# Attention stage of a transformer block: queries and keys projected once and crossed by DMA, row maxima copied by ScalarE and spread by DMA

## The chip, the cores and the metric

The kernel runs on one core of one Trainium2 chip. The metric is the device time of one execution in microseconds, the median of several runs. TensorE is called PE below, VectorE DVE, ScalarE ACT, GpSimd POOL and SyncE SP.

## The reference, cut to what matters

```python
xn = layernorm(x)                                   # x: 16 sequences x 512 x 256
h  = layernorm(xn) * ln_scale + ln_bias
q  = (h @ w_down_q.T)  @ w_up_q.T                   # 16 heads of 64
k  = (h @ w_down_kv.T) @ w_up_k.T
v  = (h @ w_down_kv.T) @ w_up_v.T
q, k = rope(q), rope(k)                             # e*cos - o*sin, e*sin + o*cos, interleaved
attn = softmax(q k^T / 8)
y1 = (attn @ v) @ w_out.T + xn
y2 = ffn with balanced routing of 8192 rows to 8 experts, 1024 each (order from 8 rounds of top-k)
out = x + y1 + y2
```

The softmax subtracts each query's row maximum. Queries and keys are computed to full float32 accuracy with matmuls that take rounded operands: an operand is split in a rounded part and a rest, and the products that matter are added.

## The kernel before

Three stages follow one another: layer norm and routing scores (to about 140 us of the profile), attention (to about 2940 us), and the experts. The change is in the second and in the weights that the first prepares.

Attention goes through 16 sequences and in each through 8 pairs of heads. One body per pair is emitted for each engine, and a hardware loop takes two sequences per turn; the last two are unrolled. Every engine's order is written out by hand, and semaphores tie them. The body of pair g on PE (from L562) does this:

- scores of pair g for key tiles 0 and 1 (L503), then a mix of four steps of row maxima for pair g+1 (`maxima`, L483, two matmuls of 128x512 into the two banks of the one tile `at_maxima`), the scores of key tiles 2 and 3, and four projections for pair g+2 (`project`, L471, three matmuls each into the one bank `at_mixed`): qA, qB, kA, kB. A is the projection, B is the projection with the columns of each rope couple swapped, made from a second, swapped copy of the weights.
- in 13 of the 16 bodies of two sequences a `total` for the routing (L538) between kA and the last maxima step,
- the transpose of the collected maxima (`maxima_rows`, L499),
- probabilities times values, with the denominators in between (L518, L529), 24 matmul records in all.

Scores 0 and 1 of the next pair follow. In the fifth and sixth body of a sequence the next sequence's transposes and latents stand behind the maxima rows. After the eighth body come the output projection (L553) and the values (L463) of the next sequence.

DVE (from L908) does routing steps; the rests of the keys (`k_rest`, L857) and of half the queries; the transpose of the denominators (L888); then reduce 0, qA times cosine, the reciprocals, reduce 1, the normalisation of the output (L906), qB times sine, reduce 2, kA times cosine, take the total, reduce 3, kB times sine. Last it spreads the 8 rows of maxima over a block diagonal of 8 x 1024 with the mask `own` (`row_maxima`, L881, line L884), and routing steps follow. The matmul of reduce j+1 may start only when reduce j has read the tile `at_maxima`.

POOL adds A and B to queries and keys (L993, L1000), adds halves of the probabilities (L1007) and makes one rest (L988). ACT rounds queries and keys, eight copies of 64x512 per pair (L653, L667), and takes the exponentials (L673). Two of the query copies and the two copies of L670 move a half to the other 64 partitions. SP (L403) only loads and stores the residual rows.

The query rows of each pair have 8 more rows for the maxima (`MROWS`), against 8 rows of ones on the side of the keys, so that the second scores matmul (L514) contracts 72 rows.

## Time and profile before

| | us |
|---|---|
| median of 3 runs | 3391.04 |
| lowest, highest | 3381.88, 3404.98 |
| the profiled execution, device time | 3401.81 |
| its span, first to last instruction | 3400.0 |
| mean granted PE clock, as a share of 2.4 GHz | 0.954 |

The profile is of one execution; its span leaves out 1.8 us around it. Times in rows are from the start of the span.

### The profile page before, as it was taken

How to read it: one execution, taken by the hardware profiler on the slowest of the kernel's cores; microseconds unless marked ns; L12 is line 12 of the kernel's file. 1: busy time of each engine (PE TensorE's matmuls, PEld its weight loads, DVE VectorE, ACT ScalarE, POOL GpSimd, SP SyncE). 2: the span in 40 equal slices, each digit the busy share in tenths (PEclk: the TensorE clock that was granted, in tenths of full speed). 3: DMA queues.
4: the chain of work that ended last, by engine and by line, in shares of the span. 5: the costliest groups of instructions: out<-in, count | busy, mean ns of one | idle time of the engine just before them, and what ended most of it. 6: DMA issues, size and time to landing. Idle time of an engine off the chain costs nothing. (4 is left out here: it accounts for less than half of the span.)

```text
span 3400.0 us, 40779 instructions
## 1 busy us (share of the span) xinstructions
PE 2886.4 (85%) x12466; PEld 1801.7 (53%) x12466; DVE 2308.9 (68%) x3526; ACT 1463.6 (43%) x1959; POOL 1518.0 (45%) x945
## 2 busy tenths in 40 slices
PE   4578888888888888888888888888888998598887
PEld 1244545454545454545454545454545454477777
DVE  4468686868686858685868586868686757265665
ACT  3445454535454545454535354545444544122322
POOL 2135353435353535343535343535343757444543
PEclk8789999999999999999999999999999999799999
DMA  6300000000000000000000000000000000323231
GB/s 229 136 1 7 13 7 14 7 13 7 14 7 13 7 14 7 13 7 14 7 13 7 14 7 13 7 14 7 13 7 13 7 13 1 96 83 108 82 109 38
DMA packets 77829, 100.81 MB, mean 30 GB/s; under 512 B 16689, under 2 KB 60593, under 8 KB 77361
## 3 DMA queue, kind: packets, MB, share of 16 engines
q1 hardware_dynamic: 67248, 72.97, 6.6%
q0 software_dynamic: 10368, 25.21, 2.3%
q8 instruction: 109, 1.79, 0.2%
q14 instruction: 104, 0.84, 0.1%
HBM read 64.57 MB, written 33.59 MB: 29 GB/s over the span
## 5 line engine op out<-in xcount | busy, mean ns | idle before, releaser
L1012 POOL TENSOR_TENSOR at_halves<-at_probs 128x1024 f32<-128x1024 f32 x256 | 608.4, 2377 | 546.6 <-ACT at_probs L678 393.6
L678 ACT ACTIVATE at_probs<-at_ring 128x1024 f32<-128x1024 f32 x512 | 511.8, 1023 | 645.1 <-PE at_ring L514 645.1
L870 DVE TENSOR_REDUCE at_mx<-at_maxima 128x2 f32<-128x1024 f32 x512 | 618.8, 1209 | 110.8 <-PE at_maxima L496 110.6
L524 PE MATMUL at_out<-at_probs,at_V 128*64 128x512 f32 x2048 | 507.3, 618 | 0.0
L496 PE MATMUL at_maxima<-at_kA,at_qC 128*128 128x512 f32 x1024 | 374.7, 448 | 155.8 <-DVE at_mx L870 127.8
L513 PE MATMUL at_ring<-at_qC,at_kA 128*128 128x512 f32 x1024 | 430.3, 420 | 0.8 <-ACT at_V L688 0.3
L514 PE MATMUL at_ring<-at_qD,at_kB 72*128 72x512 f32 x1024 | 414.1, 404 | 0.0
L991 POOL TENSOR_TENSOR at_qD<-at_qr,at_qC 64x512 fp32r<-64x512 f32 x128 | 184.6, 1442 | 461.6 <-ACT at_kA L665 461.4
L861 DVE TENSOR_TENSOR at_kA<-at_kr,at_kA 64x512 fp32r<-64x512 f32 x256 | 193.1, 754 | 245.4 <-ACT at_kA L665 227.2
L496 PEld LDWEIGHTS at_maxima<-at_kA,at_qC 128*128 128x128 f32 x1024 | 171.4, 198 | 294.4 <-DVE at_mx L870 165.3
L998 POOL TENSOR_TENSOR at_qr<-at_rot 128x512 f32<-128x512 f32 x128 | 164.2, 1283 | 285.7 <-DVE at_rot L878 285.7
L513 PEld LDWEIGHTS at_ring<-at_qC,at_kA 128*128 128x128 f32 x1024 | 201.0, 196 | 146.2 <-issue 96.8
L524 PEld LDWEIGHTS at_out<-at_probs,at_V 128*64 128x64 f32 x2048 | 139.8, 141 | 250.6 <-issue 233.5
L665 ACT CAST at_kA<-at_kr 64x512 fp32r<-64x512 f32 x256 | 157.9, 617 | 264.8 <-POOL at_kr L1005 262.8
L1253 PE MATMUL ff_ps_o<-ff_w,ff_hh 128*128 128x256 f32 x1536 | 210.3, 288 | 39.8 <-DVE ff_hh L1331 39.8
L534 PE MATMUL at_mixed<-at_halves,ones 128*64 128x512 f32 x1024 | 241.6, 592 | 0.0
L688 ACT COPY at_V<-at_ring 128x1024 f32<-128x1024 f32 x64 | 64.9, 1014 | 388.7 <-PE at_ring L438 388.7
L1253 PEld LDWEIGHTS ff_ps_o<-ff_w,ff_hh 128*128 128x128 f32 x1536 | 201.8, 192 | 55.8 <-DVE ff_hh L1331 48.0
L557 PE MATMUL at_maxima<-at_wo,at_oT 128*128 128x256 f32 x1024 | 225.3, 381 | 0.0
L514 PEld LDWEIGHTS at_ring<-at_qD,at_kB 72*128 72x128 f32 x1024 | 200.3, 196 | 41.1
L878 DVE TENSOR_TENSOR at_rot<-at_mixed,at_cos 128x512 f32<-128x512 f32 x256 | 177.0, 691 | 55.7 <-PE at_mixed L438 50.1
L557 PEld LDWEIGHTS at_maxima<-at_wo,at_oT 128*128 128x128 f32 x1024 | 193.2, 190 | 38.6 <-issue 13.0
(165 smaller groups left out, 4836.2 us busy)
## 6 DMA issues: line engine op xcount, KB each, us to landing
rows_scratch<-ln_zb SPq DMA_DIRECT2D x16, 1024.0 KB, 8.6
at_zr<-rows_scratch SPq DMA_DIRECT2D x32, 512.0 KB, 3.4
ff_raw<-in_w SPq DMA_DIRECT2D x16, 1024.0 KB, 8.2
ln_x<-in_x SPq DMA_DIRECT2D x16, 512.0 KB, 3.4
rows_scratch<-at_zr SPq DMA_DIRECT2D x16, 512.0 KB, 3.1
raw_wq<-in_wq SPq DMA_DIRECT2D x1, 1024.0 KB
raw_wk<-in_wk SPq DMA_DIRECT2D x1, 1024.0 KB
at_wo<-in_woT SPq DMA_DIRECT2D x1, 1024.0 KB
```

The costliest lines, as they stand in the source:

```text
L496: last = T.matmul(mb[:, i], qC[:, par, head, q * P:(q + 1) * P], kA[:, par, head], start=True, stop=True)
L513: T.matmul(slot[:, head], kA[:, par, head, keys], qC[:, par, head], start=True, stop=False)
L514: last = T.matmul(slot[:, head], kB[0:DH + MROWS, par, head, keys], qD[0:DH + MROWS, par, head], start=False, stop=True)
L524: last = T.matmul(po[head * DH:(head + 1) * DH], V[:, kt, h * DH:(h + 1) * DH], probs[:, p % 2, kt, head], start=(kt == 0), stop=(kt == TQ ...
L534: last = T.matmul(xb[head * DH:(head + 1) * DH], t["ones"][:, 0:DH], halves[:, half, head], start=(half == 0), stop=(half == 1))
L557: last = T.matmul(mb[:, q // 2, (q % 2) * D:(q % 2 + 1) * D], oT[:, p, q * P:(q + 1) * P], wo[:, p], start=(p == 0 and q % 2 == 0), stop=( ...
L678: A.activation(probs[:, p % 2, kt], ring[ring_local(b, "S", p, kt) % 2][:], ACT.Exp, scale=SCALE).then_inc(ring_read, 1)
L861: V_.tensor_tensor(kA[o, par, head], kr[s], kA[s, par, head].bitcast(F32), ALU.subtract).then_inc(alo_ready, 1)
L870: V_.tensor_reduce(mx[:, 2 * j:2 * j + 2], mb[:], AX.X, ALU.max, negate=True).then_inc(m_read, 1)
L991: G.tensor_tensor(qD[0:DH, p % 2, 0], qr[0:DH], qC[0:DH, p % 2, 0].bitcast(F32), ALU.subtract).then_inc(qlo_ready, 1)
L1012: G.tensor_tensor(halves[:, half], probs[:, p % 2, 2 * half], probs[:, p % 2, 2 * half + 1], ALU.add).then_inc(halves_added, 1)
L1253: last = T.matmul(acc(q), xx, ww, start=(f == 0 and m == 0 and q % 2 == 0), stop=(f == NF - 1 and m == 2), skip_group_check=True)
```

## The change

Queries and keys are projected once each (two projections per pair, no swapped weights). One DVE instruction multiplies a projection by cosine and by sine into two rows of `rot` (1024 elements out, the projection read twice by a broadcast). SP moves the sine half to the neighbouring partition of each couple with two DMAs of 64 partitions each (128 KB), into `crossed`. POOL adds `rot` and `crossed`. ACT rounds each half once (four copies per pair instead of eight); SP makes the second copies by DMA, a query and a key copy of 128 KB per head. The maxima, after their transpose, are copied by ACT from PSUM (8x128) and spread by one DMA into one row of 1024; the second scores matmul contracts 65 rows. The mask, the block diagonal and the second weight copies go. On PE the order of scores, maxima and projections changes, and SP takes nine DMAs per pair in an order of its own.

```diff
-        ("wq", [P, 2, 2, H * DH], F32R), ("wk", [P, 2, 2, H * DH], F32R),
+        ("wq", [P, 2, H * DH], F32R), ("wk", [P, 2, H * DH], F32R),
...
+            def cross(n, what, g):
+                w, done, summed = (0, q_crossed, qr_ready) if what == "q" else (1, k_crossed, kr_ready)
+                sp.wait_ge(x_read, n + 1)
+                if not (isinstance(g, int) and g == 0):
+                    sp.wait_ge(summed, g)
+                sp.dma_start(crossed[0::2, w], rot[1::2, w, 1]).then_inc(done, 16)
+                sp.dma_start(crossed[1::2, w], rot[0::2, w, 1]).then_inc(done, 16)
+            def stack(g, p, head):
+                if not (isinstance(g, int) and g == 0):
+                    sp.wait_ge(q_stacked[head], 16 * g)
+                    sp.wait_ge(k_stacked[head], 16 * g)
+                sp.wait_ge(hi_ready, 2 * g + head + 1)
+                sp.dma_start(qC[o, par, head].bitcast(F32), qC[s, par, head].bitcast(F32)).then_inc(q_stacked[head], 16)
+                sp.dma_start(kB[0:DH, par, head].bitcast(F32), kA[s, par, head].bitcast(F32)).then_inc(k_stacked[head], 16)
+            def spread_maxima(g, p):
+                sp.wait_ge(m_copied, g + 1)
+                sp.dma_start(qD[DH:DH + 1, p % 2].rearrange("o h (t n) -> o (h t) n", t=TQ).bitcast(F32),
+                             mrows[:].bitcast(F32)).then_inc(m_rows, 16)
...
             def body(i, odd, last_two):      # SP
+                for p in range(PAIRS):
+                        for head in range(2):
+                            stack(g + 1, p + 1, head)
+                        for what in ("q", "k"):
+                            cross(x_at(xs, (what, p + 2)), what, g + 2)
+                        spread_maxima(g + 1, p + 1)
+                    if p == 0:
+                        sp.wait_ge(res_stored, 16 * b + STORED0)
+                        load_z(b + 1)
+                    if p == 5:
+                        sp.dma_start(zr[:], t["rows_by_seq"][b][:, :, D:2 * D]).then_inc(res_loaded, 16)
...
             def maxima(g, p, j, b=None):     # PE
                 if j == 0 and p:
-                    pe.wait_ge(m_rows, g)
+                    pe.wait_ge(m_copied, g)
                 if j % 2 == 0:
                     pe.wait_ge(alo_ready, 2 * g + head + 1)
+                    pe.wait_ge(q_stacked[head], 16 * (g + 1))
...
             def scores(b, g, p, kt):         # PE
                 if kt == 0:
-                    pe.wait_ge(m_rows, g + 1)
+                    pe.wait_ge(m_rows, 16 * (g + 1))
                     pe.wait_ge(qlo_ready, 2 * g + 2)
-                    pe.wait_ge(kb_ready, g + 1)
+                    for head in range(2):
+                        pe.wait_ge(k_stacked[head], 16 * (g + 1))
...
                     scores(b, g, p, 0)       # PE body
                     scores(b, g, p, 1)
                     mxs(0)
-                    proj("qA")
+                    proj("q")
+                    scores(b, g, p, 2)
                     mxs(1)
-                    scores(b, g, p, 2)
-                    proj("qB")
+                    proj("k")
+                    scores(b, g, p, 3)
                     mxs(2)
-                    scores(b, g, p, 3)
-                    proj("kA")
                     if ("total", p) in X[xs[1]]:
                         total(xs, i, p)
                     mxs(3)
-                    proj("kB")
                     if nxt:
                         maxima_rows(g + 1)
...
+            def maxima_copied(g):            # ACT, behind the exponentials of the body
+                act.wait_ge(mt_full, g + 1)
+                    act.wait_ge(m_rows, 16 * g)
+                A.copy(mrows[:], mb[0:MROWS, 0, 0:P]).then_inc(m_copied, 1)
...
             def rotate(n, what, g):          # DVE
-                V_.tensor_tensor(rot[:, (0 if q else 2) + (what[1] == "B")], xb[:], (sin if what[1] == "B" else cos)[:],
+                V_.tensor_tensor(rot[:, 0 if what == "q" else 1], xb[:].unsqueeze(1).broadcast_to([P, 2, S]), turns[:],
                                  ALU.mult).then_inc(x_read, 1)
...
                     red(0)                   # DVE body
-                    turn("qA")
+                    turn("q")
                     if p:
                         reciprocals(xs, g - 1, p - 1)
                     red(1)
+                    turn("k")
                     if p:
                         normalise(b, last, g - 1, p - 1)
-                    turn("qB")
                     red(2)
-                    turn("kA")
                     if ("total", p) in X[xs[1]]:
                         take_total(xs, p)
                     red(3)
-                    turn("kB")
-                    if nxt:
-                        row_maxima(g + 1, p + 1)
                     route_second(i, xs, last_two, PAIRS * odd + p)
...
             def sum_q(g):                    # POOL; sum_k alike
+                pool.wait_ge(q_crossed, 32 * (g + 1))
+                G.tensor_tensor(qr[:], rot[:, 0, 0], crossed[:, 0], ALU.add).then_inc(qr_ready, 1)
```

## Rows read from the trace of the kernel before

**Rows 1.** Windows: from, to, length, busy us (instructions) of PE, PEld, DVE, ACT, POOL, granted clock, DMA share, GB/s
```profile
1612.01:1629.74 17.73, 15.31 (x63) 8.32 (x63) 15.75 (x25) 8.95 (x12) 8.57 (x5) 1.00 0.00 0
1534.06:1550.60 16.54, 15.14 (x61) 8.12 (x61) 12.48 (x17) 7.72 (x10) 9.02 (x6) 1.00 0.00 0
1621.00:1630.00 9.00, 6.64 (x28) 4.43 (x28) 7.79 (x12) 3.29 (x4) 5.92 (x3) 1.00 0.00 1
1629.74:1637.00 7.26, 7.25 (x32) 3.16 (x33) 6.75 (x13) 4.20 (x7) 2.53 (x2) 1.00 0.01 2
```

**Rows 2.** Timeline of DVE: start, length, engine, line, operation, in one body with a total
```profile
1620.17 1.22 DVE L870 TENSOR_REDUCE at_mx<-at_maxima 128x2 f32<-128x1024 f32 x1 [0.26 <-PE at_maxima L496]
1621.42 0.69 DVE L878 TENSOR_TENSOR at_rot<-at_mixed,at_cos 128x512 f32<-128x512 f32 x1
...
1622.95 1.19 DVE L870 TENSOR_REDUCE at_mx<-at_maxima 128x2 f32<-128x1024 f32 x1
...
1624.65 0.67 DVE L878 TENSOR_TENSOR at_rot<-at_mixed,at_sin 128x512 f32<-128x512 f32 x1
1625.25 1.21 DVE L870 TENSOR_REDUCE at_mx<-at_maxima 128x2 f32<-128x1024 f32 x1
1626.66 0.69 DVE L878 TENSOR_TENSOR at_rot<-at_mixed,at_cos 128x512 f32<-128x512 f32 x1 [0.20 <-PE at_mixed L438]
...
1628.46 1.22 DVE L870 TENSOR_REDUCE at_mx<-at_maxima 128x2 f32<-128x1024 f32 x1 [0.40 <-PE at_maxima L496]
```

**Rows 3.** Timeline of PE in the same body: first and last maxima step, transpose of the maxima
```profile
1619.50 0.63 PE L496 MATMUL at_maxima<-at_kA,at_qC 128*128 128x512 f32 x2
...
1627.72 0.71 PE L496 MATMUL at_maxima<-at_kA,at_qC 128*128 128x512 f32 x2
...
1629.74 0.27 PE L501 MATMUL at_maxima<-ident,at_mx 128*8 128x128 f32 x1 [0.61 <-DVE at_mx L870]
```

**Rows 4.** Timeline of DVE and PE in a body without a total: reduce 0, transpose
```profile
1542.21 1.23 DVE L870 TENSOR_REDUCE at_mx<-at_maxima 128x2 f32<-128x1024 f32 x1 [1.56 <-PE at_maxima L496]
...
1550.60 0.27 PE L501 MATMUL at_maxima<-ident,at_mx 128*8 128x128 f32 x1 [0.19 <-DVE at_mx L870]
```

**Rows 5.** Groups of instructions by line, 500 to 2500 us
```profile
L954 DVE TENSOR_TENSOR at_zr<-at_zr,at_maxima 128x1024 f32<-128x1024 f32 x12 | 14.7, 1222 | 148.7 <-PE at_maxima L557 148.7
```

**Rows 6.** Windows in which the granted clock is half, and those ahead of them
```profile
591.90:595.30 3.40, 1.94 (x10) 1.25 (x10) 2.38 (x4) 1.58 (x3) 2.57 (x2) 1.00 0.03 7
595.50:598.70 3.20, 3.20 (x10) 0.81 (x8) 3.00 (x8) 1.68 (x3) 2.29 (x2) 0.50 0.00 0
595.06:614.50 19.44, 16.89 (x64) 8.81 (x64) 15.75 (x25) 8.95 (x12) 8.58 (x5) 0.91 0.00 0
1578.50:1581.90 3.40, 1.65 (x6) 0.86 (x5) 1.31 (x3) 3.30 (x6) 1.79 (x1) 0.99 0.02 8
1581.90:1588.60 6.70, 4.84 (x11) 3.80 (x12) 4.32 (x6) 3.47 (x4) 2.36 (x1) 0.50 0.00 0
```

**Rows 7.** Timeline of PE and DVE in the second body of a sequence
```profile
1601.07 0.63 PE L496 MATMUL at_maxima<-at_kA,at_qC 128*128 128x512 f32 x2
...
1602.47 1.18 DVE L870 TENSOR_REDUCE at_mx<-at_maxima 128x2 f32<-128x1024 f32 x1
```

**Rows 8.** Timeline of ACT, DVE and PE in the first body of a sequence
```profile
1578.73 0.62 ACT L665 CAST at_kA<-at_kr 64x512 fp32r<-64x512 f32 x1
...
1582.49 1.22 DVE L870 TENSOR_REDUCE at_mx<-at_maxima 128x2 f32<-128x1024 f32 x1
...
1593.58 0.27 PE L501 MATMUL at_maxima<-ident,at_mx 128*8 128x128 f32 x1 [0.63 <-DVE at_mx L870]
```

**Rows 9.** DMA issues: KB each, median us from issue to landing
```profile
at_zr<-rows_scratch SPq DMA_DIRECT2D x32, 512.0 KB, 3.4
...
ident<-in_ident SPq DMA_DIRECT2D x1, 64.0 KB, 1.9
```

**Rows 10.** Timeline of DVE at the end of the first stage
```profile
122.88 2.28 DVE L138 TENSOR_TENSOR at_wq<-raw_wq,at_wq 128x2048 fp32r<-128x2048 f32 x1
```

More of the change, by code:

```diff
@@ L71, in layer_norm_stage @@
             (t["wo"][:], a["woT"].rearrange("(h p) d -> p h d", p=P)),
-            (t["cos"][:], a["cos"]), (t["sin"][:], a["sin"]), (t["own"][:], a["own_tile"]),
+            (t["turns"][:, 0], a["cos"]), (t["turns"][:, 1], a["sin"]),
             (t["gb"][:, 0], a["attn_g"]), (t["gb"][:, 1], a["attn_b"]),
@@ L276, in sem @@
             return c.enter_context(nc.semaphore("at_" + name))
-        wq, wk, wv, wd, wo, cos, sin, own, gb = [t[n] for n in ("wq", "wk", "wv", "wd", "wo", "cos", "sin", "own", "gb")]
+        wq, wk, wv, wd, wo, turns, gb = [t[n] for n in ("wq", "wk", "wv", "wd", "wo", "turns", "gb")]
         zr = sb("zr", [P, TQ, D])
@@ L362, in x_order @@
                 ahead = p + 2 < PAIRS or kind != "odd_last"
-                order += [(w, p + 2) for w in ("qA", "qB", "kA")] if ahead else []
+                order += [("q", p + 2), ("k", p + 2)] if ahead else []
                 order += [("total", p)] if kind in TOTALS and TOTALS[kind] + p < SUMS else []
-                order += [("kB", p + 2)] if ahead else []
                 order += [("list", j) for j in range(2) if LIST_AT.get((kind, j)) == p]
@@ L380, in x_uses @@
         def x_uses(i, odd, last):
-            before = 8 + (X_EVEN + X_ODD) * i + ((X_EVEN_LAST if last else X_EVEN) if odd else 0)
+            before = 4 + (X_EVEN + X_ODD) * i + ((X_EVEN_LAST if last else X_EVEN) if odd else 0)
             return before, ("odd" if odd else "even") + ("_last" if last else "")
@@ L426, in _ @@
             sp.sem_inc(res_stored, STORED0)
+            for p in range(2):
+                for j, what in enumerate(("q", "k")):
+                    cross(2 * p + j, what, p)
+                if p == 0:
+                    for head in range(2):
+                        stack(0, 0, head)
+            spread_maxima(0, 0)
             each_pair(sp, body)
@@ L474, in project @@
                     pe.wait_ge(x_read, n)
-                if p % PAIRS == 0 and what == "qA":
+                if p % PAIRS == 0 and what == "q":
                     pe.wait_ge(clo_ready, seq + 1)
                     pe.wait_ge(chi_ready, seq + 1)
-                w, swap, which = WHAT[what]
+                w, which = WHAT[what]
                 cols = slice((p % PAIRS) * P, (p % PAIRS + 1) * P)
-                mm3(xb[:], [w[:, i, swap, cols] for i in range(2)], [cl[:, i, which] for i in range(2)],
+                mm3(xb[:], [w[:, i, cols] for i in range(2)], [cl[:, i, which] for i in range(2)],
                     True, True).then_inc(x_full, 1)
@@ L507, in scores @@
                 if kt == 0:
-                    pe.wait_ge(m_rows, g + 1)
+                    pe.wait_ge(m_rows, 16 * (g + 1))
                     pe.wait_ge(qlo_ready, 2 * g + 2)
-                    pe.wait_ge(kb_ready, g + 1)
+                    for head in range(2):
+                        pe.wait_ge(k_stacked[head], 16 * (g + 1))
                 keys = slice(kt * P, (kt + 1) * P)
@@ L513, in scores @@
                     T.matmul(slot[:, head], kA[:, par, head, keys], qC[:, par, head], start=True, stop=False)
-                    last = T.matmul(slot[:, head], kB[0:DH + MROWS, par, head, keys], qD[0:DH + MROWS, par, head],
+                    last = T.matmul(slot[:, head], kB[0:DH + 1, par, head, keys], qD[0:DH + 1, par, head],
                                     start=False, stop=True)
@@ L615, in _ @@
             for p in range(2):
-                for j, what in enumerate(("qA", "qB", "kA", "kB")):
-                    project(4 * p + j if p + j else None, what, p, 0)
+                for j, what in enumerate(("q", "k")):
+                    project(2 * p + j if p + j else None, what, p, 0)
             for j in range(4):
@@ L661, in rounded @@
                 A.copy(qC[s, par, head], qr[s])
-                A.copy(qC[o, par, head], qr[s])
                 if head == 0:
@@ L665, in rounded @@
                 A.copy(kA[s, par, head], kr[s]).then_inc(hi_ready, 1)
-            def rounded_k(p):
-                par = p % 2
-                for head in range(2):
-                    last = A.copy(kB[0:DH, par, head], kr[head * DH:(head + 1) * DH])
-                last.then_inc(kb_ready, 1)
             def exps(b, g, p, kt):
@@ L966, in _ @@
             for par in range(2):
[L967 removed]
+                V_.memset(kB[DH:DH + 1, par].bitcast(F32), 1.0)
             for p in range(2):
[L969 to L970 removed]
+                for j, what in enumerate(("q", "k")):
+                    rotate(2 * p + j, what, p)
                 if p == 0:
```

103 lines of the change are left out of this document (50 added, 53 removed).

## The prediction

> **What bounds the kernel now.** I read the windows first, to see where the time repeats: the attention stage is 127 nearly equal bodies plus the turns of the sequences. A body lasts 17.73 us with a routing total and 16.54 us without one, and in it PE is busy for 15.3 and 15.1 us [rows 1]. That looks like a kernel bound by PE, and halving the projections would then pay. But the windows inside a body say otherwise. From the transpose of the maxima on, PE is busy 7.25 of 7.26 us: this is the dense half. In the other half, from the first maxima step to the next transpose, PE is busy only 6.64 of 9.00 us, DVE 7.79 of 9.00 [rows 1]. The reader is to see two stretches with two limits.
>
> The timelines show what sets the second stretch. I count from M0, the first maxima step. Reduce 0 starts 0.67 us behind it (1620.17 against 1619.50), and the transpose comes at 1629.74, 9.57 us after reduce 0 started [rows 2, 3]. In between DVE goes from one instruction to the next with almost no idle time: 0.20 us ahead of the second cosine, and some around the total, 0.40 us of it ahead of reduce 3. In a body without a total the same way takes 1550.60 - 1542.21 = 8.39 us [rows 4]. So the mixed half is set by DVE, and PE fills its waits with projections and scores. Four reduces share one PSUM tile, and each next matmul must wait for the last reduce; a multiplication by cosine or sine between two reduces hides that turn-around. This matters for what follows.
>
> **The change, the mixed half.** PE loses two projections, six matmuls. The dense half shows their price: 32 matmul records in 7.25 us [rows 1], 0.23 us each, so 1.4 us per body. That work was in the waits, so it buys nothing by itself.
>
> DVE has the same elements to multiply. One instruction of 1024 columns with a PSUM operand takes 1.22 us [rows 5], two of 512 start about 0.60 us apart, 1.2 us together. I take 1.2 us for each new one. Its bounds are 0.7 (if reading the bank twice came as one pass, the row of one 512) and 1.4 us (two rows of 0.69, laid end to end); 1.2 is the row of the same shape.
>
> Now the new chain from the start of reduce 0: reduce 1.25, q by cosine and sine 1.2, reciprocals 0.92 (the 1.53 us from 1621.42 to 1622.95 less 0.61 of the multiplication), reduce 1.11, k by cosine and sine 1.2, normalisation 0.59 (the 1.70 us from 1622.95 to 1624.65 less 1.11), reduce 2 with its end 1.23 [rows 2]. Then nothing of use stands between reduces 2 and 3: the matmul starts 0.05 later and reduce 3 some 0.75 us behind it (1628.46 against 1627.72 [rows 2, 3]), and 1.23 + 0.05 later comes the transpose. The sum is 9.6 us. With a total this is what it was (9.57): the copy of the total falls into the new gap, so the old stall around it goes and the new turn-around comes. Without a total it is 1.2 us more. There are 34 such bodies apart from the first ones of the sequences: 3 in each of 7 pairs of sequences, 13 in the last. 34 x 1.2 = **+40 us**.
>
> **The dense half on other engines.** DVE loses the spread of the maxima (1.22 us) and the last multiplication (0.6) behind reduce 3, and reaches the rests 1.8 us sooner. That helps only where DVE was late: in the second body of a sequence reduce 0 starts 1.40 us behind M0 instead of 0.67 [rows 7], 0.7 us lost. I count six or seven such bodies, mostly smaller, in two sequences, 3 us together, 8 x 3 = **-24 us**. Elsewhere this edit is free: PE's 7.25 us of dense work covers it.
>
> The new DMAs lie on three paths. A hop has up to 256 KB in two DMAs; a 64 KB one lands in 1.9 us and a 512 KB one in 3.4 [rows 9]. I take 2.5 and keep 1.9 and 4.2 (two small ones one after the other, and some) as ends. (1) Maxima: transpose, ACT copy (under the 0.62 us of a copy of 64x512 [rows 8]), hop, scores 0 of the next pair. That is 3.3 us, 5 at the high end, against the 24 records of values and denominators that PE does first, 5.4 us; hidden. (2) POOL's five instructions take 8.57 us [rows 1], 1.7 each. q is multiplied at 3.1 us after M0 (0.67 + 1.25 + 1.2), landed at 5.6, summed by 7.3, so POOL's second half-sum ends at 9 to 10; the denominators need it some 2.5 us after the transpose at 10.2. k: multiplied at 6.3, landed by 8.8, summed by 11. Hidden. (3) Stacking: behind the copy of the maxima (10.7) and the sum of k, ACT rounds q and k of head 0 by 12.0 (two copies of 0.62), landed by 14.5, head 1 by 16. M0 of the next body comes at 10.2 + 0.2 + 7.25 = 17.6. So 3 us of slack, and behind the new wait on PE stands everything. In SP's queue the stack stands ahead of the crossings, they ahead of the maxima, in the order in which their data come; the residual rows (3.4 us) only follow and have whole bodies of time.
>
> **The clock.** PE's work in the mixed half of the new order is four maxima steps (0.46 us each), two projections (0.69) and scores 2 and 3 (0.92 each), 5.1 us of 10.2, and nearly all of it stands in front. From the end of M2, about 5.7 us after M0, only M3 and perhaps the small total are left until the transpose at 10.2: under 0.7 us of work in 4.5 us. What does the clock do then? In the trace, PE was busy 1.94 of 3.40 us (ends modelled, so this is much) at full clock at 591.9, and for the next 3.2 us was granted 0.50; at the head of a sequence it was busy 1.65 of 3.40 us, and granted 0.50 for the next 6.7 us [rows 6]. No pause in the first case was over 0.9 us. The new body is far emptier than both in every turn, so I expect a fall from 2.4 to 1.2 GHz in every body, late in the mixed half, lasting into the dense half.
>
> The Trainium skill, page "TensorE: Matmul & The Clock Gate", section "A second HAM failure mode: psum-queue depth-cycling", reports a kernel whose matmul groups wait in short pauses for PSUM buffers and whose clock swings between its two levels for it. It speaks against this change; this trace shows it singly, in the rows just named.
>
> Price: a body whose clock was low at the start of its dense half, with 3.2 us of half-rate work, took 19.44 instead of 17.73 us, **1.7 us** [rows 1, 6]. That is the low end, since there the mixed half before it was fuller. At the head of a sequence the clock stayed low for 4.84 us of busy PE [rows 6]; half of that is lost where PE is the limit, 2.4 us. If the fall came early and the return late, all 7.25 us of dense work would run at half speed, 3.6 us as half of it, my high end. I take 2.5, with 0.2 for a slower M3 on DVE's path: 2.7 us. 111 bodies: **+300 us**.
>
> **Heads of sequences.** Now kA of head 0 is rounded at 1579.35, reduce 0 starts at 1582.49 and the transpose comes at 1593.58, part of it at low clock [rows 8]. New: with one copy less that rounding ends at 1578.7, the stack lands at 1581.1, reduce 0 at 1581.8, and 9.6 + 0.4 for slow maxima give 1591.8: -1.8. The dense half ahead is low as elsewhere, +2.5. 16 x 0.7 = **+11 us**. Start of the program: the splitting of weights halves for q and k (2.28 us each now [rows 10], and the roundings before), 2 MB less are loaded, and the four projections less for the first two pairs shorten the first, serial fill; I take **-13 us**, with -5 and -20 as ends.
>
> **Sum.** 40 - 24 + 300 + 11 - 13 = +314 us on the 3401.8 us of the profiled execution: 3716. That execution is 11 us above the median of the runs, so I forecast **3705 us**. With 1.7 us for the clock it is about 3590, with 3.6 about 3805.
>
> **Rivals.**
> - *The clock holds.* No single pause of the new order is over 2.3 us (M2 to M3, with the total between), and PE may be held awake by bursts in between. Then 40 - 24 - 13 stay, and the heads give 2.2 us each, -35: 3391 - 32 = 3360, and with a multiplication of less than 1.2 us (2 x 0.25 us x 127 = 64) down to 3300. It decides if M3 and the work ahead of M2 suffice. Against it: the two falls above, with more work in them. For it: bodies now hover close to such a fall and mostly keep full clock. Chance 0.13; it comes out faster or just inside 1%.
> - *The clock falls in one body of two or three.* Same mechanism, half the price: +150 instead of +300, 3550. Chance 0.10.
> - *A DMA hop becomes the bound.* With two hops of over 4 us the stacked queries land at about 18 instead of 14.5 us, past M0 at full clock (17.6); each body then waits about 1 us more, and a clock fallen as well gives 3800 and above. For it: each hop is two DMAs, and one queue takes nine per body. Against: 3 us of slack, and a low clock adds 2.5. Chance 0.07.
> - *Forecast.* 0.70, own range 3590 to 3810.
>
> **How the numbers follow.** The likeliest case gives 3705. The range goes from 3540, which takes in the half-priced case, to 3810; left out is the case in which the clock holds and the tail of late hops. Faster by over 1% (about what a measurement of this kernel can tell from no change): 0.07. Within 1%: 0.07. Slower by over 1%: 0.86.
>
> **What would show it.** The granted clock, mean 0.954 now, would fall to about 0.85, with 0.50 in windows of each body; a body would last some 20.5 us. Reduce 0 to the transpose would be 9.6 to 10 us in every body, the multiplication 1.2 us, reduce 3 idle 0.7 us for M3. Values times probabilities would show half-rate matmuls. PE would not wait for a stacked query outside the heads. I am wrong if the clock is 1.00 through a body, if DVE's chain is clearly under 9 us, or if M0 is late because of a DMA.

## The result, and the profile after

The changed kernel took 3677.3 us (median of 4 runs, 3674.42 to 3679.58), the kernel before 3398.01 us beside it (4 runs, 3381.88 to 3406.57). The ratio is 1.083, 95% interval 1.078 to 1.087. The profiled execution has a span of 3677.8 us against 3400.0, and a mean granted clock of 0.859 against 0.954: 277.8 us more.

First the windows. Columns are those of [rows 1]: from, to, length, busy us of PE, PEld, DVE, ACT, POOL, then the granted clock, DMA share and GB/s. The first line is 1000 us of the attention stage, the others one body with a total, from transpose to transpose of the maxima, in pieces.

```profile
1500.00:2500.00 1000.00, 833.22 (x3011) 457.62 (x3009) 622.28 (x905) 327.84 (x435) 390.59 (x224) 0.86 0.19 55
...
1712.06:1731.83 19.77, 16.09 (x57) 7.89 (x57) 15.81 (x27) 6.64 (x9) 9.96 (x7) 0.85 0.25 81
...
1712.06:1716.55 4.49, 4.49 (x14) 1.36 (x15) 4.08 (x12) 2.62 (x5) 3.11 (x3) 0.62 0.31 103
...
1716.55:1721.21 4.66, 4.66 (x23) 2.33 (x19) 3.09 (x5) 0.74 (x1) 0.00 (x0) 1.00 0.47 130
1721.21:1726.50 5.29, 4.63 (x19) 3.11 (x17) 4.55 (x6) 2.40 (x4) 2.38 (x1) 1.00 0.09 33
1726.50:1731.83 5.33, 2.31 (x6) 1.09 (x6) 4.09 (x6) 0.87 (x1) 4.47 (x3) 0.76 0.17 65
```

The clock goes round once per body: 1.00 from the denominators to the third maxima step M2, 0.76 from M2 to the transpose, 0.62 for the first values. Over the whole trace, 110 of the 130 stretches at half clock that begin in a body (heads of sequences left out) begin between M2 and the transpose, and none of the 112 bodies keeps the full clock throughout; in the kernel before 100 do. In the first line, the same stretch of the kernel before was granted 0.97. PE's timeline of this body shows what stands where (start, length, engine, line, operation, idle time before and its releaser):

```profile
1712.06 0.27 PE L554 MATMUL at_maxima<-ident,at_mx 128*8 128x128 f32 x1 [1.32 <-DVE at_mx L922]
1712.26 4.45 PE L578 MATMUL at_out<-at_probs,at_V 128*64 128x512 f32 x12
1716.55 1.88 PE L588 MATMUL at_mixed<-at_halves,ones 128*64 128x512 f32 x8
...
1721.21 0.63 PE L549 MATMUL at_maxima<-at_kA,at_qC 128*128 128x512 f32 x2
...
1726.62 0.70 PE L549 MATMUL at_maxima<-at_kA,at_qC 128*128 128x512 f32 x2 [0.31 <-DVE at_mx L922]
1727.64 0.38 PE L598 MATMUL at_mixed<-at_rt_cnt,ones 128*128 128x7 f32 x2 [0.32 <-DVE at_rot L929]
1729.29 1.22 PE L549 MATMUL at_maxima<-at_kA,at_qC 128*128 128x512 f32 x2 [1.27 <-DVE at_mx L922]
1731.83 0.38 PE L554 MATMUL at_maxima<-ident,at_mx 128*8 128x128 f32 x1 [1.32 <-DVE at_mx L922]
```

From M2 on PE has only M3 and a small total, with pauses of 0.3 us ahead of M2, 0.3 ahead of the total, and 1.3 each ahead of M3 and of the transpose; M3 already runs at half rate (1.22 us for two matmuls against 0.71 in [rows 3]). Then twelve matmuls of the values take 4.45 us; the same twelve took 2.79 us in the version "reorder" below, at full clock. DVE's timeline shows that M0 to M3 are paced as forecast:

```profile
1721.88 1.23 DVE L922 TENSOR_REDUCE at_mx<-at_maxima 128x2 f32<-128x1024 f32 x1 [1.96 <-PE at_maxima L549]
1723.14 1.23 DVE L929 TENSOR_TENSOR at_rot<-at_mixed,at_turns 128x1024 f32<-128x1024 f32 x1
...
1725.19 1.19 DVE L922 TENSOR_REDUCE at_mx<-at_maxima 128x2 f32<-128x1024 f32 x1
1726.30 1.21 DVE L929 TENSOR_TENSOR at_rot<-at_mixed,at_turns 128x1024 f32<-128x1024 f32 x1
...
1728.03 1.21 DVE L922 TENSOR_REDUCE at_mx<-at_maxima 128x2 f32<-128x1024 f32 x1
1729.16 0.15 DVE L784 COPY at_rt_tot<-at_mixed 128x7 f32<-128x7 f32 x1
1730.55 1.22 DVE L922 TENSOR_REDUCE at_mx<-at_maxima 128x2 f32<-128x1024 f32 x1 [1.24 <-PE at_maxima L549]
```

Only the short copy of the total stands between the reduces at 1728.03 and 1730.55, so DVE idles 1.24 us for M3: the matmul's turn-around, doubled by the low clock. The page has the same over the whole kernel (out<-in, count, busy us, mean ns, idle before and what ended it):

```profile
L922 DVE TENSOR_REDUCE at_mx<-at_maxima 128x2 f32<-128x1024 f32 x512 | 619.9, 1211 | 373.0 <-PE at_maxima L549 373.0
...
L578 PE MATMUL at_out<-at_probs,at_V 128*64 128x512 f32 x2048 | 727.4, 853 | 0.0
```

and for the kernel before:

```profile
L870 DVE TENSOR_REDUCE at_mx<-at_maxima 128x2 f32<-128x1024 f32 x512 | 618.8, 1209 | 110.8 <-PE at_maxima L496 110.6
L524 PE MATMUL at_out<-at_probs,at_V 128*64 128x512 f32 x2048 | 507.3, 618 | 0.0
```

**Where the 277.8 us are.** There are 128 transposes of the maxima in each trace, so 127 bodies between them: 15 over 30 us, the heads of the sequences, and 112 others. I split these 112 at the starts of the transpose, of M0 and of reduce 0, and took means:

| part | before | after | times 112 |
|---|---|---|---|
| transpose to M0 (the dense half) | 8.27 | 10.51 | +251 |
| M0 to reduce 0 | 0.84 | 0.75 | -10 |
| reduce 0 to transpose, 34 bodies without a total | 8.35 | 9.70 | +46 (x34) |
| the same, 78 bodies with a total | 9.59 | 9.57 | -2 (x78) |

The heads take 42.38 instead of 42.43 us (-1 in all), and the first transpose comes at 187.26 instead of 193.08 us (-6). The sum is +278. Nine tenths of the loss stand in the dense half, from which the change took none of PE's matmuls. PE is busy there for 10.39 of 10.51 us, at a mean granted clock of 0.77; before it was busy for 8.25 of 8.27 us at 0.98. So it does not wait longer there, it runs slower.

### The profile page after: what moved, and what is told of

It is laid out like the page before. It is cut to its first block and busy times, and to the rows that moved or that the text cites. A ratio compares the mean times of both kernels' runs of the same rounds, so it can differ in the third digit from the quotient of the medians.

```text
span 3677.8 us, 41492 instructions
## 1 busy us (share of the span) xinstructions
PE 2974.7 (81%) x11698; PEld 1754.2 (48%) x11698; DVE 2172.0 (59%) x3142; ACT 1164.0 (32%) x1575; POOL 1502.4 (41%) x945
## 5 line engine op out<-in xcount | busy, mean ns | idle before, releaser
L578 PE MATMUL at_out<-at_probs,at_V 128*64 128x512 f32 x2048 | 727.4, 853 | 0.0
L913 DVE TENSOR_TENSOR at_kA<-at_kr,at_kA 64x512 fp32r<-64x512 f32 x256 | 262.7, 1026 | 278.4 <-ACT at_kA L722 259.3
L568 PE MATMUL at_ring<-at_qD,at_kB 65*128 65x512 f32 x1024 | 410.8, 401 | 0.0
L578 PEld LDWEIGHTS at_out<-at_probs,at_V 128*64 128x64 f32 x2048 | 184.8, 189 | 390.3 <-issue 380.3
L549 PEld LDWEIGHTS at_maxima<-at_kA,at_qC 128*128 128x128 f32 x1024 | 179.8, 201 | 366.9 <-DVE at_mx L922 216.6
L929 DVE TENSOR_TENSOR at_rot<-at_mixed,at_turns 128x1024 f32<-128x1024 f32 x256 | 311.4, 1216 | 27.8 <-PE at_mixed L490 22.1
L1037 POOL TENSOR_TENSOR at_qr<-at_rot,at_crossed 128x512 f32<-128x512 f32 x128 | 162.0, 1265 | 388.0 <-DMA at_crossed<-at_rot 388.0
L937 DVE STREAM_TRANSPOSE at_rec<-at_mixed 128x512 f32<-128x512 f32 x128 | 91.4, 714 | 245.2 <-PE at_mixed L588 245.2
L568 PEld LDWEIGHTS at_ring<-at_qD,at_kB 65*128 65x128 f32 x1024 | 198.2, 194 | 39.9
L710 ACT CAST at_mrows<-at_maxima 8x128 fp32r<-8x128 f32 x128 | 32.6, 255 | 581.2 <-PE at_maxima L554 581.2
```

Of the source, the lines that this page charges most:

```text
L549: last = T.matmul(mb[:, i], qC[:, par, head, q * P:(q + 1) * P], kA[:, par, head], start=True, stop=True)
L568: last = T.matmul(slot[:, head], kB[0:DH + 1, par, head, keys], qD[0:DH + 1, par, head], start=False, stop=True)
L578: last = T.matmul(po[head * DH:(head + 1) * DH], V[:, kt, h * DH:(h + 1) * DH], probs[:, p % 2, kt, head], start=(kt == 0), stop=(kt == TQ ...
L913: V_.tensor_tensor(kA[o, par, head], kr[s], kA[s, par, head].bitcast(F32), ALU.subtract).then_inc(alo_ready, 1)
L929: V_.tensor_tensor(rot[:, 0 if what == "q" else 1], xb[:].unsqueeze(1).broadcast_to([P, 2, S]), turns[:], ALU.mult).then_inc(x_read, 1)
```

## The experiments

**1 and 2. Idle matmuls in the place of the removed work.** The changed kernel, with matmuls of 128x512 behind M2 and M3 that write `at_mixed` and that nobody reads. They do no useful work; only what PE is busy with in the pause differs. "fill65" has eleven of them per body, against six matmuls that the change removed, and "fill22" has four.

```diff
                     mxs(2)
+                    if ahead:
+                        filler(x_at(xs, ("k", p + 2)), 6)       # "fill22": 2
                     if ("total", p) in X[xs[1]]:
                         total(xs, i, p)
                     mxs(3)
+                    if ahead:
+                        filler(..., 5)                          # "fill22": 2
```

> The changed kernel with 11 more matmuls of 128x512 per body of pairs, into at_mixed once its last reader is done: 6 behind the third maxima step, 5 behind the fourth. Their results are read by nobody. Theory 1 (PE is starved in the mixed half, its clock falls, and the dense half pays): more work on PE makes the kernel faster. The granted clock goes from 0.859 to at least 0.94, values times probabilities run at full rate, reduce 0 to transpose stays at 9.5 to 9.9 us, transpose to M0 goes from 10.5 to about 8.3 us on average, 2.2 to 2.5 us per body, so 3677 - 260 = about 3400 us (3370 to 3450). Theory 2 (the DMA hops and the waits on them made the bodies longer): nothing shorter, 3670 to 3700, as PE has 2.5 us more work per body in its waits. Theory 3 (DVE's chain with nothing between reduces 2 and 3 is what costs, the clock is only a sign): 3677 within 0.5%.

> As fill65, with 2 and 2 extra matmuls (0.9 us per body instead of 2.5). Theory 1: the clock still falls in many bodies, not in all; a time between 3400 and 3677, about 3550, and a granted clock between 0.87 and 0.94. Theories 2 and 3: 3677 within 0.5%.

"fill65" took 3405.39 us beside 3403.53 us for the kernel before, ratio 1.001 (1.000 to 1.003), at a mean clock of 0.963. Eleven useless matmuls per body take 272 us from the 3677.3. A body of "fill65" in windows, M0 to transpose and transpose on, then the stage:

```profile
1717.37:1726.62 9.25, 8.62 (x35) 6.14 (x35) 8.01 (x10) 2.80 (x3) 5.38 (x3) 1.00 0.29 89
1726.62:1737.00 10.38, 10.34 (x44) 5.12 (x44) 7.79 (x13) 4.87 (x8) 4.63 (x4) 1.00 0.36 104
...
1500.00:2500.00 1000.00, 932.14 (x3867) 567.19 (x3867) 685.34 (x1004) 358.43 (x479) 436.12 (x249) 0.99 0.21 60
```

The clock is 1.00 in both halves, and 104 of the 112 bodies keep it throughout. The dense half falls from 10.51 to 8.48 us in the mean, so 227 of the 272 us come from there, and another 34 from the heads (40.13 us each).

That "fill65" and the kernel before agree is in part a coincidence. From transpose to transpose, the first fourteen sequences take 2346.8 us against 2388.4, 42 us less, and the last two 352.7 against 301.1, 52 us more. In the last two none of the 13 bodies between the heads has a total, and in a body without one the way from reduce 0 to the transpose is 1.1 us longer than before (9.45 against 8.35 us); DMAs also land late there, as the last section shows. With the clock held, the changed kernel gains in fourteen sequences and loses in two.

"fill22" took 3502.39 us, ratio 1.031 (1.028 to 1.034), clock 0.922: four matmuls hold the clock throughout in 30 of the 112 bodies only.

**3. The kernel before with less work.** Here the two swapped projections shrink to one matmul of 2 columns each; their products are left out.

```diff
-                mm3(xb[:], [w[:, i, swap, cols] ...], [cl[:, i, which] ...], True, True).then_inc(x_full, 1)
+                if swap:
+                    T.matmul(xb[:, 0:2], t["ident"][:], t["ones"][:, 0:2], start=True, stop=True).then_inc(x_full, 1)
+                else:
+                    mm3(xb[:], [w[:, i, swap, cols] ...], [cl[:, i, which] ...], True, True).then_inc(x_full, 1)
```

> The kernel before, whose two projections with swapped weights (qB, kB) are cut from three matmuls of 512 columns to one of 2 columns each; nothing else changes, DVE, ACT, POOL and all waits stay. What it leaves out: the swapped projection (columns of the unswapped one stand in the bank). It takes 0.69 - 0.2 = 0.5 us of PE work twice out of each mixed half, which DVE sets. Theory 1 (less work on PE starves its clock): slower than the kernel before although it does less, by up to 2.5 us in each of 111 bodies; more is left in the mixed half than in the changed kernel (4 us spread over it, some of it late), so I expect a fall in half of the bodies or more: 3500 to 3620, clock 0.88 to 0.93. Theory 3 (DVE's chain alone): 3395 or a little less. Theory 2 (DMA): no DMA here, 3395.

3531.05 us, ratio 1.037 (1.033 to 1.041), clock 0.903. DVE's instructions, POOL's, ACT's and the DMAs are those of the kernel before; PE does some 0.8 to 1.0 us less per body (twice a projection of 0.69 us less the 0.2 to 0.3 us of the small matmul), and the kernel is 125 us slower. PE in its timeline: M2, the first matmul behind it, M3, the transpose and the values:

```profile
1702.66 1.22 PE L499 MATMUL at_maxima<-at_kA,at_qC 128*128 128x512 f32 x2 [1.03 <-DVE at_mx L873]
1703.67 0.63 PE L516 MATMUL at_ring<-at_qC,at_kA 128*128 128x512 f32 x1
...
1707.58 0.72 PE L499 MATMUL at_maxima<-at_kA,at_qC 128*128 128x512 f32 x2
1709.62 0.38 PE L504 MATMUL at_maxima<-ident,at_mx 128*8 128x128 f32 x1 [1.20 <-DVE at_mx L873]
1709.92 4.17 PE L527 MATMUL at_out<-at_probs,at_V 128*64 128x512 f32 x12
```

The clock is low twice in this body: it is 0.51 from 1702.66 to 1706.00 us, behind the pause of 1.03 us ahead of M2, and 0.50 from 1709.90 to 1712.00, behind the pause of 1.20 us ahead of the transpose. In 42 of the 112 bodies it stays full throughout. The loss is shared: the dense half grows from 8.27 to 8.96 us, and the way from reduce 0 to the transpose, in bodies with a total, from 9.59 to 10.25, because DVE now waits for matmuls at half clock (1.39 us ahead of a cosine at 1706.52 us).

**4. The changed kernel without its DMA hops.** ACT makes the second copies again, and POOL adds the sine half without crossing (the crossing is left out). Only the spread of the maxima stays a DMA.

```diff
-                            stack(g + 1, p + 1, head)
-                            cross(x_at(xs, (what, p + 2)), what, g + 2)
...
                 A.copy(qC[s, par, head], qr[s])
+                A.copy(qC[slice((1 - head) * DH, (2 - head) * DH), par, head], qr[s])
...
-                G.tensor_tensor(qr[:], rot[:, 0, 0], crossed[:, 0], ALU.add).then_inc(qr_ready, 1)
+                G.tensor_tensor(qr[:], rot[:, 0, 0], rot[:, 0, 1], ALU.add).then_inc(qr_ready, 1)
```

> The changed kernel without crossing and without stacking by DMA: POOL adds the sine row uncrossed (so queries and keys are not those of the reference; the crossing is left out), and ACT makes the second copies as in the kernel before. The row of maxima is still spread by DMA. Theory 1: the clock and the bodies stay, 0.86 and 20.5 us; only the late landings of the last two sequences go, some 15 us, so 3660 (3640 to 3680). Theory 2: the waits go with the DMAs, 3400 to 3450.

3662.38 us, ratio 1.078 (1.075 to 1.081), clock 0.860. The 1024 DMAs less are worth 15 us, and by the trace all of it lies in the last two sequences (13.5 and 1.2 us): each of the first fourteen takes the same time as in the changed kernel to within 1 us, thirteen of them to 0.1. The edit also gives ACT four copies per pair, so this is the sum of both: the heads are 1.3 us longer (43.70 against 42.38), the bodies a little shorter. As the cause of 278 us the hops are out.

**5. The maxima's part alone.** The kernel before, with ACT's copy behind the exponentials and one DMA into one row.

```diff
-                        row_maxima(g + 1, p + 1)                 # DVE
+                        maxima_copied(g + 1)                     # ACT
+                        spread_maxima(g + 1, p + 1)              # SP
```

> The kernel before with one part of the change alone: the row maxima are copied by ScalarE behind the exponentials and spread by one DMA into one row; projections, swapped weights, the order of PE and all copies stay as before. My theory (the loss is the clock, and the clock falls because PE's work between the row maxima is gone): this part takes nothing from PE's mixed half, so the granted clock stays at 0.95 to 0.96, and DVE reaches the rests 1.2 us sooner, which pays 0 to 24 us; 3375 to 3410 us. Rival (the path transpose, ScalarE copy, DMA is too long and holds up scores 0 of the next pair): PE waits ahead of scores 0 in each body, 0.5 us or more times 127, 3460 us and above.

3393.03 us beside 3401.83, ratio 0.999 (0.997 to 1.001), clock 0.956. No difference that can be measured: the edit takes nothing from PE's mixed half and hides its hop. So the loss belongs to the other part of the change, the halved projections and the order around them.

**6. Another order.** The changed kernel with the work of PE spread evenly between the maxima steps: q ahead of M1, scores 2 behind it, k and scores 3 ahead of M3; on DVE the multiplication of k stands between reduces 2 and 3.

```diff
                     proj("q")
-                    scores(b, g, p, 2)
                     mxs(1)
-                    proj("k")
-                    scores(b, g, p, 3)
+                    scores(b, g, p, 2)
                     mxs(2)
+                    proj("k")
+                    scores(b, g, p, 3)
+                    mxs(3)
                     if ("total", p) in X[xs[1]]:
                         total(xs, i, p)
-                    mxs(3)
```

> The changed kernel with another order of the mixed half and nothing else: PE M0, q, M1, scores 2, M2, k, scores 3, M3, total; DVE reduce 0, turn q, reciprocals, reduce 1, normalisation, reduce 2, turn k, reduce 3, take the total. The turn of k now stands between reduces 2 and 3, so their turn-around is covered. Chain from reduce 0 to the transpose: 8.8 us instead of 9.6 (1.25 + 1.2 + 0.9 + 1.1 + 0.75 + 1.15 + 1.2 + 1.25). Theory 1: PE's work is also spread over the mixed half, so the clock falls less often; between 3590 (falls in every body still) and 3330 (never), I take 3450 with a clock of 0.90. Theory 2: the crossing of k starts 2 us later, so 3677 or longer. Theory 3: 0.7 us less per body, 3600.

3470.78 us, ratio 1.022 (1.018 to 1.025), clock 0.915: 207 us of the loss return without any added or removed work. The edit moves work on DVE too, but its chain did not become the 8.8 us that were expected: reduce 0 to the transpose takes 9.31 us without a total and 9.53 with one. What fell is the dense half, from 10.51 to 8.73 us in the mean. PE's timeline shows the values at full rate behind M3 and the transpose:

```profile
1646.20 0.62 PE L549 MATMUL at_maxima<-at_kA,at_qC 128*128 128x512 f32 x2
1647.26 0.38 PE L598 MATMUL at_mixed<-at_rt_cnt,ones 128*128 128x7 f32 x2 [0.43 <-DVE at_rot L929]
1648.31 0.27 PE L554 MATMUL at_maxima<-ident,at_mx 128*8 128x128 f32 x1 [0.67 <-DVE at_mx L922]
1648.51 2.79 PE L578 MATMUL at_out<-at_probs,at_V 128*64 128x512 f32 x12
```

**7 to 9. Useful work instead of idle work.** The dense half has 24 records of values and denominators; two of the four tiles of values can be had early. "tvafter" puts them behind M2 and behind M3.

```diff
                     mxs(2)
+                    times_v(b, g, p, 0)
                     if ("total", p) in X[xs[1]]:
                         total(xs, i, p)
                     mxs(3)
+                    times_v(b, g, p, 1)
...
-                    for kt in range(TQ - 1):
+                    for kt in range(2, TQ - 1):
                         times_v(b, g, p, kt)
```

> The changed kernel, with useful work in place of the idle matmuls of fill65: the products of probabilities and values of key tiles 0 and 1 (8 matmul records, 1.8 us) are moved from the dense half to behind M2 and M3. Theory 1: the clock holds as in fill65 (PE has 6.9 of 10 us in the mixed half) and the dense half is 1.8 us shorter, so 3405 - 1.8 x 111 = 3205 if DVE and the stack DMA keep up; DVE needs 6.1 us between transpose and reduce 0 and gets 6.3, the stack lands 4.4 us behind the transpose and M0 comes at 5.7. With some waits 3200 to 3300. Theory 2: the DMA waits stay, 3600 or more.

3343.65 us, ratio 0.982 (0.979 to 0.984), clock 0.943. It is faster than both kernels and leaves nothing out, but 3205 was expected, with a range of 3200 to 3300. The median of its 112 bodies is 16.5 us, and the mean 18.43: those behind the fifth and sixth body of a sequence take 21.0 and 23.6 us (18.5 and 20.4 in the kernel before). PE and DVE at such a place, and POOL beside them:

```profile
938.15 0.73 PE L549 MATMUL at_maxima<-at_kA,at_qC 128*128 128x512 f32 x2 [0.47 <-DMA at_qC<-at_qC]
942.84 0.63 PE L488 MATMUL at_mixed<-at_cl,at_wq 128*128 128x512 f32 x1 [3.96 <-DVE at_rec L939]
```

```profile
935.80 3.62 DVE L915 TENSOR_TENSOR at_kA<-at_kr,at_kA 64x512 fp32r<-64x512 f32 x2 [2.79 <-ACT at_kA L724]
939.34 2.82 DVE L920 TENSOR_TENSOR at_qD<-at_qr,at_qC 64x512 fp32r<-64x512 f32 x1
```

```profile
937.14 1.72 POOL L1032 TENSOR_TENSOR at_qD<-at_qr,at_qC 64x512 fp32r<-64x512 f32 x1
939.05 2.57 POOL L1052 TENSOR_TENSOR at_halves<-at_probs 128x1024 f32<-128x1024 f32 x1 [0.18 <-ACT at_probs L731]
```

PE stands 3.96 us until the transpose of the denominators (`at_rec`) has read the bank `at_mixed`, and DVE comes to it late: ahead of it stands a rest of 64x512 that takes 2.82 us. PE comes back at half clock. A shorter dense half has uncovered what it covered: the rests and the stacking hop.

A second part of the shortfall lies in the last two sequences. They take 356.9 us, 4 more than in "fill65" and 56 more than in the kernel before, while the first fourteen take 68 us less than in "fill65". The fifteenth alone takes 196.9 us, against 162 to 166 for those ahead of it, the first apart.

"tvreorder" has the same two tiles behind M3 in the order of "reorder".

> The order of the run reorder, with both products of values (key tiles 0 and 1) behind M3 and ahead of the total. Theory 1: chain 8.8 us, dense half 5.65 us, 15.1 us per body, if the clock holds (PE 6.9 of 9.5 us in the mixed half); the crossing of k starts 2 us later, so stack and rests may be late. 3100 to 3250, I take 3170. With the clock falling between M1 and M2 in some bodies (a pause of 1.8 us there) 3300.

3467.11 us, ratio 1.017 (1.014 to 1.020), clock 0.899: missed by 297 us. It puts useful work behind M3 where the pauses lie ahead of it, and the clock is no better than in "reorder": of the 95 stretches at half clock that begin in its 112 bodies, 84 begin between M0 and M3. "tvbefore" makes the move in the kernel before, with the first tile ahead of M3 and kB behind the second.

> The kernel before with the same move: products of key tiles 0 and 1 ahead of and behind the last maxima step, kB after them. Its mixed half is PE 6.6 of 9 us busy and has some 2.5 us of waits; 1.8 us moved into them. Theory 1: the mixed half grows little, the dense half is 1.8 us shorter, and the clock falls nowhere: 3200 to 3300, I take 3250. If PE becomes the bound of the mixed half, 3300 to 3350.

3598.25 us, ratio 1.057 (1.054 to 1.060), clock 0.917: missed by 348 us, and of the wrong sign. DVE in its timeline, the last reduce, the sine that now waits for a kB behind two tiles, and the spread of the maxima behind it:

```profile
1704.46 1.23 DVE L872 TENSOR_REDUCE at_mx<-at_maxima 128x2 f32<-128x1024 f32 x1 [1.51 <-PE at_maxima L496]
1706.36 0.69 DVE L880 TENSOR_TENSOR at_rot<-at_mixed,at_sin 128x512 f32<-128x512 f32 x1 [0.67 <-PE at_mixed L438]
1707.08 1.22 DVE L886 TENSOR_TENSOR at_qD<-at_maxima,at_own 8x1024 fp32r<-8x1024 f32 x1
```

The move puts 0.9 us of PE's work ahead of M3 and as much ahead of kB, both of which DVE's chain waits for. Reduce 0 to the transpose grows from 9.59 to 11.74 us with a total. M0 then waits for the rests (1.50 us at 1713.59 us of its trace), and the clock falls there: it is 0.50 from 1715.50 to 1720.00 us, and 71 of the 81 stretches at half clock in its bodies begin between M0 and M1.

**10 to 12. What holds "tvafter" back.** "tvact" is "tvafter" with the second copies by ACT, as in the kernel before, and the crossing still by DMA. "tvfill" is "tvafter" with three idle matmuls behind M2 and two behind M3. "tvactfill" has both edits.

```diff
-                            stack(g + 1, p + 1, head)            # "tvact"
+                A.copy(qC[slice((1 - head) * DH, (2 - head) * DH), par, head], qr[s])
+                        rounded_k(p + 1)
...
+                        filler(x_at(xs, ("k", p + 2)), 3)        # "tvfill"
```

> The version with two tiles of values moved behind M2 and M3 (3343.65 us), in which the second copies of queries and keys are made by ScalarE as before, and not by SP's DMAs; the crossing and the spread of the maxima stay DMAs. Theory A (what is left over 16.0 us in a body there is the wait of M0 for the stacked query, a hop of 2.4 us and its queue): that wait goes, the second bodies go from 17 to 18 us back to 16 to 17, the clock rises from 0.943 to 0.96 and more; 3240 to 3310 us. Theory B (it is DVE that is late there, its instructions stretched beside POOL): M0 waits for DVE's rests instead, and ScalarE has four copies of 0.6 us more per body ahead of its exponentials; 3340 to 3400 us.

> The version with two tiles of values moved behind M2 and M3 (3343.65 us, clock 0.943), with three idle matmuls of 0.22 us behind the values after M2 and two behind those after M3, which write a bank that nobody reads. If its falls of the clock begin in the pauses around M2 and M3: the clock rises to 0.97, and about 130 bodies lose less than 0.1 us each by the idle work; 3290 to 3320 us. If they begin in the wait ahead of M0, as its trace looks: 3335 to 3370 us, no gain or a small loss.

> Both edits together: second copies by ScalarE and the five idle matmuls. If the wait for the stacking DMA and the pauses both cost: the sum of the two gains, 3220 to 3290 us, clock 0.97 and more. If DVE is what is late: 3330 us and above, as the version with ScalarE's copies alone.

"tvact": 3318.49 us beside 3401.83, ratio 0.977 (0.973 to 0.981), clock 0.937, the best of all. The time lies between the two ranges, and neither theory's condition holds whole: the clock did not rise. Second bodies of a sequence fall from 17.52 to 16.02 us and the inner bodies by 0.52 us in the mean (-58), as theory A has it, but the heads, with ACT's longer chain, grow from 38.12 to 40.22 us (+32); and what ends M0's idle time is now a rest:

```profile
L542 PE MATMUL at_maxima<-at_kA,at_qC 128*128 128x512 f32 x1024 | 367.9, 442 | 55.6 <-DVE at_kA L916 30.8
```

against, in "tvafter",

```profile
L549 PE MATMUL at_maxima<-at_kA,at_qC 128*128 128x512 f32 x1024 | 365.9, 440 | 113.0 <-DMA at_qC<-at_qC 44.1
```

"tvfill": 3432.87 us, ratio 1.010 (1.006 to 1.014), clock 0.944, so 89 us slower than "tvafter" at the same clock, and beyond both ranges of its expectation. "tvactfill": 3398.61 us, ratio 0.999 (0.997 to 1.001), clock 0.943, 80 us slower than "tvact"; only "3330 us and above" was expected for the case that DVE is late, so this settles little. Five idle matmuls cost 0.73 us per inner body here (19.16 against 18.43), while eleven cost nothing that shows in the changed kernel: there they stood in pauses, here useful work fills most of these pauses, and the idle matmuls delay M3 and the transpose. In all four kernels no stretch at half clock in the 112 bodies begins between M1 and the transpose; 21 to 26 in each begin between M0 and M1, and 6 to 10 in the dense half. So the falls that are left come with the waits around M0, and no longer in the pauses around M2 and M3.

## Why the prediction was right

It gave 3705 us and slower by over 1%; measured are 3677. Against the profiled execution the terms compare so:

| term | forecast | measured |
|---|---|---|
| no-total bodies, DVE's new chain | +40 | +46 |
| late DVE bodies | -24 | -10 |
| clock | +300 | +251 dense half, -2 mixed |
| heads | +11 | -1 |
| start | -13 | -6 |
| sum | +314 | +278 |

- **What bounds the body** held: the mixed half is DVE's chain, and six matmuls less on PE buy nothing. "thinbefore" shows it, and shows more: they had a use, which was to hold the clock.
- **DVE's chain** held in both kinds of bodies: 9.70 us without a total and 9.57 with one, forecast 9.6. The idle time ahead of reduce 3, forecast 0.7 us, is 1.13 us without a total and 0.87 with one in the mean: the low clock reaches M3. The multiplication took 1.23 us, forecast 1.2; reading the bank once for two products gave nothing. The rivals' bound of 0.7 us is out.
- **The clock** is the cause, and this is shown: idle matmuls bring the time back ("fill65"), removing work from the kernel before costs time ("thinbefore"), and a new order alone returns three quarters ("reorder"). Its size was taken too high. The dense half lost 2.24 us per body, forecast 2.5. The 0.2 us for a slower M3 was charged to every body: in only 40 of the 112 does M3 take over 1 us; in the others the clock fell later, and the bodies with a total got no longer. The body was forecast at some 20.5 us, and is 20.86 in the mean.
- **Late DVE bodies** were mis-sized: M0 to reduce 0 gained 0.09 us per body, 10 us and not 24. "rowmax", which has this part alone, gains 9 us or nothing.
- **Heads** were mis-sized, by 12 us: the price of the low clock in the dense half was charged there as elsewhere, but the heads show no net loss. Whether the price was smaller or the gain by the earlier copies larger was not told apart.
- **The DMA hops** were taken a little short: each DMA of the stack lands 2.2 or 2.4 us after its issue in the median, and the second is issued 0.5 us behind the first, so a hop takes some 2.9 us, forecast 2.5. In the typical body it is hidden all the same. One place was not foreseen: the last two sequences, below.
- The forecast that PE would wait for no stacked query outside the heads held but for six bodies, 8.9 us in all, five of them in the last two sequences. The changed kernel's low clock adds 2.2 us of cover. In "fill65" M0 waits for it in ten bodies, and in "tvafter" in 29 (35.0 us).
- Some of the closeness is luck. The clock and the heads came out 63 us below their forecasts, the chain, the late bodies and the start 27 us above theirs, so the sum is off by only 36. And the median stands 27.7 us below the forecast in part because the runs of the kernel before, beside it, had a median 7 us above the one that it started from.
- The Trainium skill, page "TensorE: Matmul & The Clock Gate", section "A second HAM failure mode: psum-queue depth-cycling", has a kernel whose short pauses between groups of matmuls swing the clock. This trace agrees: pauses of at most 1.3 us in the body shown (2.1 us ahead of M3 in a body without a total), and granted clocks of 1.00, 0.76 and 0.62 in turn.

## What to carry to other kernels

Before taking work from an engine that idles, look at what its idle time does to PE's clock: PE's work in a stretch paced by another engine can be worth more than it costs. Here the place to put useful matmuls was the stretch from M2 to the transpose, ahead of the dense one; an idle matmul cost nothing that shows while that stretch had pauses, and 0.15 us once useful work stood in them, so it is a tool to test the cause and not a cure. When a dense stretch is shortened, list first what it covered: of the 200 us reckoned for "tvafter" against "fill65", 62 came. The stacking hop had 25 us of the rest (by "tvact", net of its cost at the heads); the rests beside POOL and the last two sequences were seen in the traces and not priced by a run of their own. And a kernel whose last part runs under other conditions than the loop deserves its own sum: against the kernel before, the last two sequences lost 52 to 62 us in the changed kernel, "fill65", "tvafter" and "tvact" alike.

## What the hardware did that was not expected

**Crossings landed late beside POOL's indirect DMAs.** In the last two sequences POOL scatters the order with indirect DMAs. SP issued the crossing of q at 2937.47 and 2938.00 us of the changed kernel's trace; POOL could add only at 2953.72:

```profile
2937.99 0.96 POOL L1058 DMA_INDIRECT order_scratch<-token_ids,at_rt_ge  x1 [0.30 <-issue]
...
2940.21 2.35 POOL L1050 TENSOR_TENSOR at_halves<-at_probs 128x1024 f32<-128x1024 f32 x1
2953.72 1.26 POOL L1037 TENSOR_TENSOR at_qr<-at_rot,at_crossed 128x512 f32<-128x512 f32 x1 [11.16 <-DMA at_crossed<-at_rot]
```

It took 15.7 us from the second issue to the addition; in the 130 additions that had to wait for their crossing, the median is 2.25 us. Six more additions of q in these sequences wait 5.7 to 10.8 us; elsewhere, the two ahead of the first body apart, none waits over 5. Stacked queries, 2.2 us in the median, take up to 8.9 us to land there. The 512 KB of residual rows in this place took 11.1 us to land, against 3.6 in the median. The body from 2944.29 to 2973.40 us took 29.1 us. "nodma", without these DMAs, is faster in just these sequences, the fifteenth by 13.5 us; "tvact", which keeps the crossings and drops the stacking, takes 193.0 us for it against 161 to 163 for those ahead. But the cause (the indirect DMAs, or the memory that they write) was not tested alone.

**DVE beside POOL.** A rest of 64x512 takes DVE 0.68 us alone, and took 2.82 us at 939.34 in "tvafter", next to an addition of 2.57 us on POOL that began at 939.05. Of the 384 rests in that trace none takes over 0.69 us unless an instruction of POOL runs at the same time. The reductions, which read PSUM, stay at 1.18 to 1.23 us in all 512 cases, there and in both kernels. The Trainium skill, page "SBUF — State Buffer", section "SBUF: two separate sides", says that GpSimd and a VectorE instruction with two SBUF inputs hold one pair of ports in turn, each for its whole instruction. The trace agrees: 2.82 us is the remainder of POOL's instruction (2.3 us, to 941.6) and 0.5 us more.

**ACT and the heads.** With four more copies of 0.62 us per pair on ACT in the place of the stacking DMAs, each head of a sequence takes 2.1 us more (40.22 us in "tvact" against 38.12 in "tvafter") and an inner body 0.52 us less.
